# Two transposes of the second half: by DMA on ScalarE's queue in place of TensorE

**Profiler page.** The page is one execution under the profiler, slowest core; times in us unless marked ns, Lnnn a source line. Parts: engine busy times, 40 slices in busy tenths (PEclk is TensorE's granted clock), DMA queues, the critical chain, the costliest instruction groups (busy, mean ns, idle before and its releaser), DMA issues.

```text
span 1429.3 us, 19910 instructions; the slowest of 8 cores (1421.4 to 1429.3 us)
## 1 busy us (share of the span) xinstructions
PE 1356.2 (95%) x6757; PEld 636.8 (45%) x6890; DVE 812.6 (57%) x1400; ACT 365.8 (26%) x733; POOL 61.1 (4%) x73
## 2 busy tenths in 40 slices
PE   1777999999999999999999999999989999999998
PEld 1443444444444444444444444444434444444444
DVE  4653775456547546554755654655455555555555
ACT  3792221212112121211212222121113232332321
POOL 2331000000000000000000000000000000000000
PEclk9998999999999999999999999999999999999999
DMA  9816549119364281461752232143096143332422
GB/s 249 257 56 98 97 89 133 30 30 138 69 84 80 45 118 28 87 93 30 105 89 43 56 64 36 26 88 58 27 305 247 60 144 101 129 122 82 144 89 89
DMA packets 32017, 139.89 MB, mean 98 GB/s; under 512 B 2832, under 2 KB 17328, under 8 KB 18864
## 3 DMA queue, kind: packets, MB, share of 16 engines
q0 software_dynamic: 7248, 59.94, 26.6%
q1 hardware_dynamic: 23856, 72.36, 15.3%
q10 hardware_dynamic: 816, 6.33, 1.4%
HBM read 174.43 MB, written 36.70 MB: 148 GB/s over the span
## 4 chain that ended last, share of the span: by engine, by line
PE 91%; ACT 3%; DMA 3%; issue 2%; DVE 1%; POOL 0%; ACTq 0%; DVEq 0%; POOLq 0%; SPq 0%
PE ps L407 62%; PE ps L575 16%; PE ps L492 4%; PE ps L522 4%; PE ps L397 3%; ACT aop L598 2%; DMA sg<-woutb 1%; PE ps L506 1%; DMA wat_s<-wat 1%; DMA wset<-wp 1%; PE ps L382 1%; DVE stats L750 1%; PE ps L518 0%; ACT L624 0%; ACT L586 0%
## 5 line engine op out<-in xcount | busy, mean ns | idle before, releaser
L407 PE MATMUL ps<-aop,wset 128*128 128x512 bf16 x4116 | 902.2, 379 | 4.4
L407 PEld LDWEIGHTS ps<-aop,wset 128*128 128x128 bf16 x4200 | 411.0, 98 | 495.5
L575 PE MATMUL ps<-aop,wset 128*128 128x512 bf16 x872 | 203.5, 382 | 7.9 <-ACT ps L606 6.6
L659 ACT ACTIVATE cu<-ps 128x512 f32<-128x512 f32 x75 | 44.8, 597 | 354.6 <-PE ps L407 343.1
L575 PEld LDWEIGHTS ps<-aop,wset 128*128 128x128 bf16 x896 | 86.8, 98 | 107.3 <-issue 9.8
L624 ACT ACTIVATE sg<-ps 128x512 bf16<-128x512 f32 x128 | 74.9, 598 | 162.2 <-DVE ps L876 67.0
L870 DVE TENSOR_TENSOR cu<-ps,cu 128x512 f32<-128x512 f32 x75 | 51.8, 691 | 95.2 <-PE ps L407 89.2
L885 DVE TENSOR_TENSOR ps<-ps,cu 128x512 f32<-128x512 f32 x75 | 52.2, 696 | 77.8 <-PE ps L407 77.8
L876 DVE TENSOR_TENSOR ps<-ps,cu 128x512 f32<-128x512 f32 x75 | 52.5, 700 | 72.2 <-PE ps L407 71.6
L397 PE MATMUL ps<-aop,wset 128*128 128x512 bf16 x311 | 78.1, 412 | 14.4 <-DMA wset<-wp 9.2
L873 DVE TENSOR_TENSOR cu<-ps,cu 128x512 f32<-128x512 f32 x75 | 51.9, 692 | 69.2 <-PE ps L407 68.4
(11 more groups left out here) (104 smaller groups left out, 825.6 us busy)
## 6 DMA issues: line engine op xcount, KB each, us to landing
wset<-wp POOLq DMA_DIRECT2D x45, 1024.0 KB, 10.0
aop<-x SPq DMA_DIRECT2D x16, 1024.0 KB, 17.7
wob<-wo POOLq DMA_DIRECT2D x4, 2048.0 KB, 27.3
wset<-x SPq DMA_DIRECT2D x8, 1024.0 KB, 6.5
fh<-x SPq DMA_DIRECT2D x8, 1024.0 KB, 5.2
gs<-og SPq DMA_DIRECT2D x28, 256.0 KB, 7.2
wset<-gs SPq DMA_DIRECT2D x8, 896.0 KB, 8.2
aop<-wob ACTq DMA_DIRECT2D x3, 2048.0 KB, 16.5
```

What stands on the lines that cost most here:

```text
L407: ins = e.matmul(out, w_op(m, wop)[:, kk * 128:(kk + 1) * 128], a_op(i, op)[:, kk * H:(kk + 1) * H], start=(kk == 0 and name in ("P1", "P6 ...
L575: ins = e.matmul(ps[n][:], tokens, wo_sb[n][:, k * 512:(k + 1) * 512], start=False, stop=(k == KD - 1), skip_group_check=True)
```

**Timings so far.**

| what | value |
|---|---|
| time, median of 3 runs | 1431.62 us (1431.46 to 1433.05) |
| time of the profiled execution | 1430.86 us |
| its span, slowest core (core 4) | 1429.3 us |
| spans of the eight cores | 1421.4 to 1429.3 us |
| TensorE matmul busy, share of the span | 1356.2 us, 95% |
| VectorE, ScalarE busy | 812.6 us (57%), 365.8 us (26%) |
| TensorE busy, 1225 to 1250 us | 24.83 of 25.00 us, granted clock 1.00 |
| DMA busy share, 1225 to 1250 us | 0.37 |

**Reference program.**

```python
x = x + attn(layernorm(x))        # attn returns y + its own input
x = x + ffn(layernorm(x))
# attn: xn = rmsnorm(x)
#   gate = silu(xn Wga) * (xn Wgb);  f = sigmoid(xn Wf + b);  z = (xn Wz) * sigmoid(xn Wzg)
#   h[t] = f[t] * h[t-1] + z[t];     y = (gate * h) Wout + b
# ffn (32 experts, rank 16):
sc = h @ Wr.T                                  # [t, 32]
m = one_hot(top_k(sc, 2)).sum(-2)
g = softmax(sc) * m;  g = g / (g.sum() + 1e-8)
hU = einsum('bth,shr->btsr', h, U)             # [t, 32 * 16]
out = einsum('bts,btsr,srh->bth', g, hU, V)
out = out * (0.9 + 0.2 * (g @ sigmoid(attr @ Wa)))
```

**Change tried.** The second normalisation `h2` of chunks 0 to 13 and the scaled U product `gu` of chunks 0 to 12 are transposed by DMA, issued on ScalarE's queue, straight into `h2t` and `gut`; TensorE's transposes and their evictions stay for the later chunks. V of chunk c-2 goes behind the third output block instead of the second, scores and U of chunk c-1 behind the fourth instead of the third, and the programs of VectorE and ScalarE are put in that order. V's blocks use PSUM banks 4, 5, 7, 4.

```diff
@@ -58,7 +58,7 @@
 
 def v_bank(c, n):
 
-    return n if c >= NC - 3 else (6, 4, 5, 6)[n]
+    return n if c >= NC - 3 else (4, 5, 7, 4)[n]
 
 
 def step_bank(h):
@@ -225,6 +225,8 @@
     b_ld = signal("b_ld", 16)
     g_ld = [signal(f"g_ld{b}", 16) for b in range(2)]
     x2_ld = [signal(f"x2_ld{b}", 16) for b in range(2)]
+    h2t_ld = [signal(f"h2t_ld{b}", 16) for b in range(2)]
+    gut_ld = [signal(f"gut_ld{b}", 16) for b in range(2)]
     out_st = [signal(f"out_st{b}", 16) for b in range(4)]
 
     pe_aw = signal("pe_aw")
@@ -480,12 +482,18 @@
             ins.then_inc(pe_route.sem, pe_route.mark(c, "gut"))
 
         def v_of(c, ns):
-            e.wait_ge(act_route.sem, act_route.at(c, "gut"))
+            if c < NC - 3:
+                e.wait_ge(gut_ld[c % 2].sem, gut_ld[c % 2].at(c))
+            else:
+                e.wait_ge(act_route.sem, act_route.at(c, "gut"))
             for n in ns:
                 if c == NC - 3:
                     e.wait_ge(dve_x1.sem, dve_x1.at(NC - 1, n))
                 elif c > NC - 3:
                     e.wait_ge(dve_out.sem, dve_out.at(c - 1, n))
+                elif n == 2:
+
+                    e.wait_ge(dve_route.sem, dve_route.at(c, "gu"))
                 elif n == 3:
                     e.wait_ge(dve_out.sem, dve_out.at(c, 0))
                 for k in range(4):
@@ -494,25 +502,26 @@
                                    start=(k == 0), stop=(k == 3))
                 ins.then_inc(pe_v.sem, pe_v.mark(c, n))
 
-        def transpose_h2(c, v):
-
+        def transpose_h2(c):
             e.wait_ge(act_ln2.sem, act_ln2.at("h2", c))
             e.wait_ge(dve_ln2.sem, dve_ln2.at("h2", c))
-            if v >= 0:
-                e.wait_ge(dve_out.sem, dve_out.at(v, 1))
+            e.wait_ge(dve_out.sem, dve_out.at(NC - 4, 3))
             for k in range(KD):
-                if k == 8 and v >= 0:
-                    e.wait_ge(dve_out.sem, dve_out.at(v, 2))
                 ins = e.transpose(psb[4 + k // 8][:, (k % 8) * 128:(k % 8 + 1) * 128],
                                   h2[c % 2][:, k * 128:(k + 1) * 128], idbf[:])
             ins.then_inc(pe_h2t.sem, pe_h2t.mark(c))
 
-        def scores_and_u(c, v):
-
-            e.wait_ge(dve_ln2.sem, dve_ln2.at("h2t", c))
-            e.wait_ge(act_ln2.sem, act_ln2.at("h2t", c))
-            if v >= 0:
-                e.wait_ge(dve_out.sem, dve_out.at(v, 3))
+        def scores_and_u(c):
+            if c < NC - 2:
+                e.wait_ge(h2t_ld[c % 2].sem, h2t_ld[c % 2].at(c))
+                if c >= 1:
+                    e.wait_ge(dve_out.sem, dve_out.at(c - 1, 2))
+            else:
+                e.wait_ge(dve_ln2.sem, dve_ln2.at("h2t", c))
+                e.wait_ge(act_ln2.sem, act_ln2.at("h2t", c))
+            if c >= 1:
+
+                e.wait_ge(dve_route.sem, dve_route.at(c - 1, "gu"))
             ht = h2t[c % 2]
             for k in range(KD):
                 ins = e.matmul(sc_ps, ht[:, k * 128:(k + 1) * 128], wr_sb[:, k * NE:(k + 1) * NE],
@@ -525,34 +534,30 @@
 
         for c in range(NC - 1):
             wout(e, c, 0)
-            if c >= 2:
-                transpose_gu(c - 2)
             wout(e, c, 1)
+            wout(e, c, 2)
             if c == 2:
                 e.wait_ge(uv_ld[1].sem, uv_ld[1].at("all"))
             if c >= 2:
                 v_of(c - 2, range(4))
-            if c >= 1:
-                transpose_h2(c - 1, c - 2)
-            wout(e, c, 2)
+            wout(e, c, 3)
             if c == 1:
                 e.wait_ge(uv_ld[0].sem, uv_ld[0].at("all"))
             if c >= 1:
-                scores_and_u(c - 1, c - 2)
-            wout(e, c, 3)
+                scores_and_u(c - 1)
 
         wout(e, NC - 1, 0)
         transpose_gu(NC - 3)
         wout(e, NC - 1, 1)
-        transpose_h2(NC - 2, NC - 4)
+        transpose_h2(NC - 2)
         wout(e, NC - 1, 2)
         wout(e, NC - 1, 3)
-        scores_and_u(NC - 2, NC - 4)
+        scores_and_u(NC - 2)
         v_of(NC - 3, range(4))
-        transpose_h2(NC - 1, NC - 4)
+        transpose_h2(NC - 1)
         transpose_gu(NC - 2)
         v_of(NC - 2, range(1))
-        scores_and_u(NC - 1, NC - 4)
+        scores_and_u(NC - 1)
         v_of(NC - 2, range(1, 3))
         transpose_gu(NC - 1)
         v_of(NC - 2, range(3, 4))
@@ -689,8 +694,8 @@
             e.activation(w[:, 5:6], w[:, 6:7], AF.Identity, scale=w[:, 4:5]
                          ).then_inc(act_ln2.sem, act_ln2.mark("shift", c))
             e.wait_ge(act_ln2.sem, act_ln2.at("shift", c))
-            if c >= 2:
-                e.wait_ge(pe_h2t.sem, pe_h2t.at(c - 2))
+            if 2 <= c < NC:
+                e.wait_ge(h2t_ld[c % 2].sem, h2t_ld[c % 2].at(c - 2))
             e.activation(h2[c % 2][:, 0:1024], x1[c % 4][:, 0:1024], AF.Identity,
                          bias=w[:, 5:6], scale=w[:, 4:5]).then_inc(act_ln2.sem, act_ln2.mark("h2", c))
 
@@ -713,21 +718,35 @@
             e.activation(pexp[:, (c % 2) * NE:(c % 2 + 1) * NE], sc_ps, AF.Exp,
                          bias=r[:, 0:1], accum_out=r[:, 1:2]).then_inc(act_route.sem, act_route.mark(c, "exp"))
 
+        def h2t_dma(c):
+            e.wait_ge(act_ln2.sem, act_ln2.at("h2", c))
+            e.wait_ge(dve_ln2.sem, dve_ln2.at("h2", c))
+            if c >= 2:
+                e.wait_ge(pe_route.sem, pe_route.at(c - 2, "hu"))
+            e.dma_start_transpose(out=h2t[c % 2].rearrange("p (k t) -> p k t", k=KD), in_=h2[c % 2]
+                                  ).then_inc(h2t_ld[c % 2].sem, h2t_ld[c % 2].mark(c))
+
+        def gut_dma(c):
+            e.wait_ge(dve_route.sem, dve_route.at(c, "gu"))
+            if c >= 2:
+                e.wait_ge(pe_v.sem, pe_v.at(c - 2, 3))
+            e.dma_start_transpose(out=gut[c % 2].rearrange("p (k t) -> p k t", k=4), in_=gu[c % 2]
+                                  ).then_inc(gut_ld[c % 2].sem, gut_ld[c % 2].mark(c))
+
+
         for c in range(NC - 1):
-            if c >= 1:
-                h2_of(c - 1)
-            if c >= 2:
-                gut_of(c - 2)
             if c >= 1:
                 bias_of(c, 3)
             bias_of(c + 1, 0)
+            if c >= 2:
+                gut_dma(c - 2)
             bias_of(c + 1, 1)
-            if c >= 1:
-                h2t_of(c - 1)
             bias_of(c + 1, 2)
+            h2_of(c)
+            if c < NC - 2:
+                h2t_dma(c)
             if c >= 1:
                 exp_of(c - 1)
-        h2_of(NC - 2)
         gut_of(NC - 3)
         bias_of(NC - 1, 3)
         h2t_of(NC - 2)
@@ -923,16 +942,14 @@
         for c in range(NC - 1):
             x1_of(c, 0)
             x1_of(c, 1)
+            x1_of(c, 2)
             if c >= 2:
                 add_v(e, c - 2)
-            if c >= 1:
-                h2t_half(e, c - 1)
-            x1_of(c, 2)
+            x1_of(c, 3)
+            norm2(e, c)
             if c >= 1:
                 route_head(e, c - 1)
                 route_tail(e, c - 1)
-            x1_of(c, 3)
-            norm2(e, c)
         x1_of(NC - 1, 0)
         x1_of(NC - 1, 1)
         h2t_half(e, NC - 2)
@@ -1011,7 +1028,9 @@
                         ).then_inc(dve_route.sem, dve_route.mark(c, "rf"))
         e.wait_ge(dve_route.sem, dve_route.n)
         e.wait_ge(pe_route.sem, pe_route.at(c, "hu"))
-        if c >= 2:
+        if 2 <= c < NC - 1:
+            e.wait_ge(gut_ld[c % 2].sem, gut_ld[c % 2].at(c - 2))
+        elif c == NC - 1:
             e.wait_ge(pe_route.sem, pe_route.at(c - 2, "gut"))
         e.scalar_tensor_tensor(gu[b].rearrange("p (e r) -> p e r", r=R),
                                ps[6][:].rearrange("p (e r) -> p e r", r=R), r[:, 7:8],
```

**Forecast.** TensorE was taken to set the second half's time, other engines fitting in its shadow. From 1431.62 us, less 15.2 for transposes removed, plus 2 for the end wait, came 1418.4; predicted 1419 us, range 1414 to 1438.

**After the run.** The kernel now needs 3.2% more time.

The changed kernel takes 1478.49 us (lowest 1477.56), against 1431.54 us of the kernel before on the same chip: a ratio of 1.0325, 95% interval 1.0305 to 1.0345. It is slower by 47 us.

A forecast was written before the change was run, and what follows sets the result against it.

The forecast's parts named there:

- a transpose costs TensorE 0.055 us: TensorE, second half: solved from the profile before; taking 276 transposes off TensorE was to remove 15.2 us.
- the scaled product ready 8.7 us after the fourth block: Scaled U product: VectorE's fourth-block sum and normalisation, 4.3 us, then routing, 4.2 us, put it some 8.7 us after that block.
- issues the small transpose near 10.3 us: ScalarE, after a bias behind a 0.75 us sum; TensorE reaches V at 13.8 us or later, leaving about 3.5 us.
- just fit: Small transpose before V: 128 KB expected to land within about 3.5 us, as a plain 1024 KB load landed in 5.2 us.
- The wait of about 2 us forecast for chunk 13's product at the end: End of kernel: TensorE wants that product after one U and one output block, 6.9 us, and waits about 2 us.
- The strongest way to slower: Transposes slow to issue on ScalarE, or to land; small one 2.2 us late in 13 chunks: +29 us, 1447 us.
- The chance of 0.26 for slower: Whole kernel: probability given to a slower result, beside 0.62 for faster and 0.12 for same.

**Why the prediction was wrong.**

The main cause: ScalarE's queue is taken for 4.1 to 7.5 us (median 5.8) while it issues the large DMA transpose, and the exponential of the chunk before stood behind that issue. Routing, scaling and the small transpose all hang on the exponential, so the small transpose came out late and TensorE waited for it in front of V. Moving only the exponential ahead of the large transpose brought the time from 1478.5 to 1435.0 us; moving the small transpose ahead of it as well, to 1422.1 us, below the 1431.6 us of before and 3 us from the forecast of 1419. With the large transpose back on TensorE and the small one alone on DMA, TensorE waited for no small transpose in front of V and the kernel took 1435.8 us, so neither the landing of the small one nor the later place of V and the scores is the cause.

Point by point:

- That a transpose costs TensorE 0.055 us, 15.2 us in all, agrees with what was measured. The scores of two undisturbed chunks before, and of two of the kernel with the large transpose last:

```profile
1225.20 0.55 PE L518 MATMUL ps<-wr_sb,aop 128*128 128x32 bf16 x16
...
1247.44 0.55 PE L518 MATMUL ps<-wr_sb,aop 128*128 128x32 bf16 x16
```

```profile
1116.58 0.56 PE L527 MATMUL ps<-wr_sb,aop 128*128 128x32 bf16 x16
...
1137.70 0.55 PE L527 MATMUL ps<-wr_sb,aop 128*128 128x32 bf16 x16
```

  A chunk takes 1137.70 - 1116.58 = 21.12 us, against 22.24 us before: 1.12 us less, where 20 x 0.055 = 1.10 us was forecast.
- The step that failed was the time at which the small transpose is issued: the scaled product ready 8.7 us after the fourth block, then "ScalarE then does a bias (behind another 0.75 us sum) and issues the small transpose near 10.3 us". It let the exponential start as soon as its mask was ready and put the issue of the large transpose, which stands ahead of it in ScalarE's program, at nothing. With the scores starting at 1223.67 us in the changed kernel, the scaled product was ready 13.5 us later, not 8.7, and the small transpose was issued 14.3 us later. TensorE wanted V at 14.4 us.
- The wait follows the length of that issue. In the 13 chunks with a small transpose it is the issue less 2.4 to 3.0 us: an issue of 4.08 us gave a wait of 1.08, 5.26 gave 2.55, 6.87 gave 4.17, 7.37 gave 4.96. So this order had room, by an estimate from these pairs, for an issue of some 2.7 us.
- The 8.7 us itself was well sized: with the exponential moved ahead alone the product was ready 1239.06 - 1230.40 = 8.7 us after the scores' start. The length of the routing was not the fault, but what stood in front of it.
- That the landing of the small transpose would "just fit" in 3.5 us was right: 2.5 us in the changed kernel. The wait of about 2 us forecast for chunk 13's product at the end came too, as 1.68 us.
- The strongest way to slower named the mechanism, a slow issue that holds up the exponential, with a miss of 2.2 us a chunk and 1447 us. The miss was 41.5 / 13 = 3.2 us, and it cost more than its length. Thirteen chunks without a wait would take 13 x 21.12 = 274.6 us; they took 331.0 us. Of the 56.4 us between, 41.5 are the waits and 12.9 the seven V products that ran at a lowered clock behind them. The last 2.0 are about 13 times 0.16 us: without a wait TensorE's next product starts 0.43 us after the start of a block's last pair, which the profile gives 0.59 us, and the waits are counted from the end of the pair. The first chunks add 2.45 us: the first large issue also held back the fourth bias, which the fourth block of chunk 1 waited for.
- No row of the profile before showed the issue of a transpose; the only issues in view were plain ones of 0.3 to 0.4 us on SyncE's queue. The chance of 0.26 for slower was too small for a term of which nothing was known and that stood on the path of every chunk.

The Trainium skill, page "Advanced Engine Details and Errata", section "X-Bar Transpose (TRN2)", states that transpose DMAs are as fast as regular ones. The trace does not bear that out for the large one: with 512 KB it landed 7.9 us after the start of its issue (median), while plain loads of 1024 KB took 6.3 and 6.8 us. The time of the issue is in the 7.9 us. How large the gap is depends on the place: with the large transpose last on ScalarE it landed in 5.1 us, beside loads of 7.0 and 7.7 us.

What is argued and not shown: that TensorE's lowered clock follows from the wait. All six V products behind waits of 3.33 us and more ran long, but so did one behind 2.33 us, while one behind 3.04 us ran its usual 3.61 us. With the large transpose last, where V waited 1.67 us at most, all 13 took 3.61 or 3.62 us.

**What to carry to other kernels.**

A DMA issued from a compute engine's queue can hold that engine, as the large transpose held ScalarE for 4.1 to 7.5 us here: look for what stands behind it in the same program, and put short work that others wait for (here an exponential of 0.29 us) ahead of it. When work is taken off the bounding engine, follow the longest chain that now feeds it through every in-order queue that it crosses. A wait of the bounding engine can cost more than its length when its clock is low behind it: here 12.9 us beside 41.5 us of waits.

**What was not expected of the hardware.**

The issue of the large transpose has no fixed length. In the changed kernel, where it stood some 4 us behind the issue of the loads and stores on SyncE's queue, it took 6.8 to 7.5 us behind three of them (five chunks, 6.87 us at 1252.61 us) and 4.1 to 6.0 us behind two (eight chunks, 5.26 us at 1228.79 us). The same split holds with the exponential ahead (6.3 to 7.6 and 4.0 to 5.5 us). With the large transpose last in order, some 9 us behind them, it is 3.7 to 4.9 and 1.7 to 3.1 us, median 2.4 us. The first chunk's, some 5 us behind a 1024 KB load, is left out of these counts; it took 5.8, 5.9 and 7.8 us in the three kernels. Traffic of the other queue goes along with the length; whether it is the cause was not tested separately. With the large one last the small transpose, sent out nearer to the loads, also landed later: 3.7 us in the median and up to 7.1 us. That is the rest of the wait for it, 4.3 us in four chunks.

In the changed kernel the 27 transposes moved 9.05 MB in 36192 packets, all under 512 bytes, and took 14.3% of the DMA engines' time from 1075 to 1440 us; the plain queue moved 39.01 MB in 32.5%.
